# Layer normalization: groups of four chunks, or one running order of chunks

**Trace summary.** One profiled execution on the slowest core, in us unless ns is written; L12 is line 12 of the kernel. 1 busy time (PEld: TensorE's weight loads), 2 busy tenths in 40 slices (PEclk: granted clock), 3 DMA queues, 4 the chain that ended last, 5 costly groups with the idle time before them and its releaser, 6 DMA issues. The chain is left out here.

```text
span 8410.1 us, 96905 instructions
## 1 busy us (share of the span) xinstructions
PE 7060.8 (84%) x27744; PEld 3568.5 (42%) x27744; DVE 6722.0 (80%) x8419; ACT 5247.1 (62%) x6758; POOL 3545.4 (42%) x1678
## 2 busy tenths in 40 slices
PE   6899989987889989997859999999777777777769
PEld 2333333333333333332438999998433322222244
DVE  6999999996999999996755556555588888888854
ACT  2555555553555555553624555555499999999955
POOL 2999999991999999994000000000000000000004
PEclk9999999999899999998979999999799999999988
DMA  2333333220333333231012333322100000000000
GB/s 70 109 105 105 107 109 109 100 102 3 109 110 107 106 107 107 103 109 35 1 57 52 52 53 52 52 53 48 41 1 1 1 1 1 1 1 1 1 0 21
DMA packets 223771, 484.23 MB, mean 58 GB/s; under 512 B 21785, under 2 KB 95769, under 8 KB 221601
## 3 DMA queue, kind: packets, MB, share of 16 engines
q1 hardware_dynamic: 223424, 480.13, 19.2%
HBM read 461.17 MB, written 18.87 MB: 57 GB/s over the span
## 5 line engine op out<-in xcount | busy, mean ns | idle before, releaser
L588 DVE TENSOR_TENSOR_SCAN h_b<-ps_da_b,state_b,dbx_b 128x512 f32<-128x512 f32 x2048 | 2484.6, 1271 | 14.9 <-PE ps_y_b L416 13.9
L624 POOL TENSOR_TENSOR h_b<-h_b,c_all_b 128x1024 f32<-128x1024 f32 x1024 | 2392.2, 2355 | 100.5 <-ACT state_b L486 99.9
L499 ACT ACTIVATE ps_da_b<-delta_b,neg_a_b 128x512 f32<-128x512 f32 x2048 | 1403.7, 690 | 1509.4 <-DVE h_b L588 1497.8
L416 PE MATMUL ps_y_b<-h_b,common_sb 128*128 128x512 f32 x4096 | 2116.9, 655 | 137.3 <-ACT y_b L491 128.7
L2277 POOL TENSOR_TENSOR gpart<-glate 128x256 f32<-128x256 f32 x64 | 46.3, 724 | 4415.3 <-ACT glate L2232 4412.7
L416 PEld LDWEIGHTS ps_y_b<-h_b,common_sb 128*128 128x128 f32 x4096 | 792.1, 205 | 1447.3 <-issue 1256.0
L1890 ACT ACTIVATE u_tok<-u_tok 128x4096 f32<-128x4096 f32 (+13 forms) x427 | 1272.9, 3052 | 19.5 <-DVE u_tok L1964 19.2
L1964 DVE TENSOR_SCALAR u_tok<-g_rep,f_bias 128x1024 f32<-128x1024 f32 (+17 forms) x1708 | 992.3, 646 | 216.6 <-PE ps_s L1933 215.1
L1671 DVE TENSOR_TENSOR v_lo<-s_ps_v,v_hi 128x512 fp32r<-128x512 f32 x1024 | 693.1, 692 | 572.8 <-ACT v_hi L1642 569.8
L1642 ACT ACTIVATE v_hi<-s_ps_v 128x512 fp32r<-128x512 f32 x1024 | 613.1, 599 | 661.1 <-PE s_ps_v L1578 602.5
L1933 PE MATMUL ps_s<-u_tok,w 128*32 128x512 f32 (+11 forms) x6152 | 685.4, 559 | 369.5 <-ACT u_tok L1890 369.5
(11 more groups left out here) (332 smaller groups left out, 9468.7 us busy)
## 6 DMA issues: line engine op xcount, KB each, us to landing
c_all_b<-bc_rows SPq DMA_DIRECT2D x512, 512.0 KB, 3.6
b_all_b<-bc_rows SPq DMA_DIRECT2D x384, 256.0 KB, 3.4
phi_in<-phi_table SPq DMA_DIRECT2D x256, 256.0 KB, 4.8
spectrum<-x_spec SPq DMA_DIRECT2D x32, 256.0 KB, 4.6
spec_in<-spectrum SPq DMA_DIRECT2D x64, 128.0 KB, 2.7
xt<-in_x_cm_dram SPq DMA_DIRECT2D x4, 1024.0 KB, 7.8
x_spec<-in_m_plus_dram SPq DMA_DIRECT2D x4, 1024.0 KB, 7.1
x_spec<-in_m_minus_dram SPq DMA_DIRECT2D x4, 1024.0 KB, 9.1
```

What stands on the lines that cost most here:

```text
L416: pe.matmul(ps_y[:, half, :], cm("ident"), h[H_AT[n]][:, half, :], start=(n == 0), stop=(n == NS - 1)).then_inc(y_summed, 1)
L499: act.activation(da[half][:, :], delta[s][:, half, :], ACT.Exp, scale=neg_a[:, k, half, n:n + 1]).then_inc(da_ready, 1)
L588: dve.tensor_tensor_scan(h[r][:, half, order], da[half][:, order], dbx[n % NR][:, half, order], state[:, k % 2, half, n:n + 1], ALU.mult, ...
L624: pool.tensor_tensor(h[H_AT[n]][:, :, :], h[H_AT[n]][:, :, :], halves(c_all[n // NQ % NR][:, n % NQ, :], 2), ALU.mult).then_inc(hc_ready, 2)
```

**Old kernel.**

| what | value |
|---|---|
| time, median of 3 | 8423.62 us |
| profiled execution: its own time, its span | 8412.51 us, 8410.1 us |
| mean granted TensorE clock | 0.937 |
| TensorE, VectorE, ScalarE busy, share of the span | 84%, 80%, 62% |
| n2a: first matmul 4058.6, last product's start 4096.5 and 0.7 | 38.6 us |
| n2f: 4293.8 to 4334.6 and 0.7 | 41.5 us |
| n3a: 5952.8 to 5993.5 and 0.7 | 41.5 us |
| n3f: 8107.2 to 8145.1 and 0.7 | 38.6 us |
| in a norm, per instruction: difference, product | 0.682, 0.693 us |
| in a norm: square, logarithm, exponential | 0.630, 0.670, 0.629 us |

**Task.**

```python
def _ln_t(v, eps=1e-5):
    m = jnp.mean(v, axis=-1, keepdims=True)
    s = jnp.var(v, axis=-1, keepdims=True)
    return (v - m) / jnp.sqrt(s + eps)
...
t = t + _L2_attn_ref(_ln_t(t), ...)
t = t + _L2_ffn_ref(_ln_t(t), ...)
t = t + _L3_attn_ref(_ln_t(t), ...)
t = t + _L3_ffn_ref(_ln_t(t), ...)
```

**Change tried.** The loop is written out as straight code. Each engine takes one chunk after another, with its later steps on earlier chunks between: TensorE does the mean of chunk t and the variance of t-2; ScalarE the square of t, the logarithm of t-2 and the exponential of t-3; VectorE the difference of t and the product of t-3. The waits that guard the four buffers are now given for each chunk.

```diff
--- before.py
+++ after.py
@@ -911,7 +911,7 @@
 def layer_norm(nc, xt, cm, u, name):
 
 
-    G = 4
+    G, AHEAD = 4, 2
     with ExitStack() as ctx:
         p = Place(nc, ctx)
         d = [p.sb(f"{name}_d{s}", [P, CH]) for s in range(G)]
@@ -926,52 +926,58 @@
         ln_ready = p.sem(name + "_ln_ready")
         rstd_ready = p.sem(name + "_rstd_ready")
         u_ready = p.sem(name + "_u_ready")
+        def chunk(t):
+            return slice(t * CH, (t + 1) * CH)
+
         with nc.Block() as block:
             @block.tensor
             def _(pe):
-                with pe.Fori(0, NC // G) as i:
-                    for s in range(G):
-                        t = i * G + s
-                        pe.matmul(psm[s][:, :], cm("ones128"), xt[:, bass.ds(t * CH, CH)],
-                                  start=True, stop=True).then_inc(mean_ready, 1)
-                    for s in range(G):
-                        t = i * G + s
-                        pe.wait_ge(sq_ready, t + 1)
-                        pe.matmul(psv[s][:, :], cm("ones128"), sq[s][:, :],
-                                  start=True, stop=True).then_inc(var_ready, 1)
+                for t in range(NC + AHEAD):
+                    if t < NC:
+                        if t >= G:
+                            pe.wait_ge(d_ready, t - G + 1)
+                        pe.matmul(psm[t % G][:, :], cm("ones128"), xt[:, chunk(t)], start=True, stop=True).then_inc(mean_ready, 1)
+                    v = t - AHEAD
+                    if v >= 0:
+                        pe.wait_ge(sq_ready, v + 1)
+                        if v >= G:
+                            pe.wait_ge(ln_ready, v - G + 1)
+                        pe.matmul(psv[v % G][:, :], cm("ones128"), sq[v % G][:, :], start=True, stop=True).then_inc(var_ready, 1)
 
             @block.scalar
             def _(act):
                 act.preload_act_table_set(LN_SET)
-                with act.Fori(0, NC // G) as i:
-                    for s in range(G):
-                        t = i * G + s
+                for t in range(NC + AHEAD + 1):
+                    if t < NC:
                         act.wait_ge(d_ready, t + 1)
-                        act.activation(sq[s][:, :], d[s][:, :], ACT.Square).then_inc(sq_ready, 1)
-                    for s in range(G):
-                        t = i * G + s
-
-                        act.wait_ge(var_ready, t + 1)
-                        act.activation(lv[s][:, :], psv[s][:, :], ACT.Ln, bias=cm("eps")).then_inc(ln_ready, 1)
-                        act.wait_ge(ln_ready, t + 1)
-                        act.activation(lv[s][:, :], lv[s][:, :], ACT.Exp, scale=-0.5).then_inc(rstd_ready, 1)
+                        if t >= G:
+                            act.wait_ge(var_ready, t - G + 1)
+                        act.activation(sq[t % G][:, :], d[t % G][:, :], ACT.Square).then_inc(sq_ready, 1)
+                    v = t - AHEAD
+                    if 0 <= v < NC:
+                        act.wait_ge(var_ready, v + 1)
+                        if v >= G:
+                            act.wait_ge(u_ready, v - G + 1)
+                        act.activation(lv[v % G][:, :], psv[v % G][:, :], ACT.Ln, bias=cm("eps")).then_inc(ln_ready, 1)
+                    if 1 <= v <= NC:
+                        act.wait_ge(ln_ready, v)
+                        act.activation(lv[(v - 1) % G][:, :], lv[(v - 1) % G][:, :], ACT.Exp, scale=-0.5).then_inc(rstd_ready, 1)
 
             @block.vector
             def _(dve):
-                dve.sem_inc(u_ready, LAST)
-                with dve.Fori(0, NC // G) as i:
-
-                    dve.wait_ge(u_ready, i * G + LAST)
-                    for s in range(G):
-                        t = i * G + s
+                BACK = G - 1
+                for t in range(NC + BACK):
+                    if t < NC:
                         dve.wait_ge(mean_ready, t + 1)
-                        dve.tensor_tensor(d[s][:, :], xt[:, bass.ds(t * CH, CH)], psm[s][:, :],
-                                          ALU.subtract).then_inc(d_ready, 1)
-                    for s in range(G):
-                        t = i * G + s
-                        dve.wait_ge(rstd_ready, t + 1)
-                        dve.tensor_tensor(u[:, bass.ds(t * CH, CH)], d[s][:, :], lv[s][:, :],
-                                          ALU.mult).then_inc(u_ready, 1)
+                        if t >= G:
+                            dve.wait_ge(u_ready, t - G + 1)
+                            dve.wait_ge(sq_ready, t - G + 1)
+                        dve.tensor_tensor(d[t % G][:, :], xt[:, chunk(t)], psm[t % G][:, :], ALU.subtract).then_inc(d_ready, 1)
+                    w = t - BACK
+                    if w >= 0:
+                        dve.wait_ge(rstd_ready, w + 1)
+                        dve.tensor_tensor(u[:, chunk(w)], d[w % G][:, :], lv[w % G][:, :], ALU.mult).then_inc(u_ready, 1)
+
 
 
 def linear_attention(nc, xt, cm, wc, u):
```

**Predicted.** It took a closed ScalarE-VectorE loop, 3.44 us paid every chunk, to bound each norm: about 8 us, 11 turns and 6 us of tail make 52 us, +13.5 us four times, 8423.6 + 54 = 8478 us, range 8458 to 8496.

**Outcome.** The edit cost 0.54% of the run time.

The changed kernel took 8475.02 us (median; 8463.56 to 8478.4) against 8423.62 us: ratio 1.0054, 95% interval 1.0043 to 1.0065, so 36 to 55 us slower. The interval is as wide as that because single executions scatter, by 12 us from lowest to highest in the one kernel and by 15 us in the other, also in code that the change doesn't touch: in the six profiles of this case the first norm began between 4058.6 and 4077.3 us, behind the same instructions.

A forecast was written before the change was run, and what follows sets the result against it.

The forecast's parts named there:

- the drain: In each norm, the last product, next differences and squares empty the pipeline once a group of four, 9.05 us a group.
- TensorE isn't on this chain: In each norm, TensorE runs two chunks ahead, so it isn't on the loop that every chunk pays.
- The turn of 3.44 us: Loop between ScalarE and VectorE in each norm: five start-to-start steps sum to 3.44 us a chunk against 2.26 before.
- Difference to square: From the start of VectorE's difference to the start of ScalarE's square: 0.72 us of the loop.
- square to logarithm: On ScalarE, from the start of the square to the start of the logarithm: 0.53 us of the loop.
- logarithm to exponential: On ScalarE, start to start: 0.6 us of the loop, 0.70 with the dependence that falls away.
- exponential to product: From the start of ScalarE's exponential to the start of VectorE's product: 0.76 us of the loop.
- product to difference: On VectorE, start to start: 0.83 us; it held a loop's branch before, and 0.7 instead would take 6 us off.
- A norm of 52 us: Each norm: about 8 us until difference 4, 11 turns of 3.44, about 6 us of tail; before 38.6 or 41.5 us.
- 54 us in all: Whole kernel: +13.5 us in each of four norms, +54 us on 8423.6 us.
- Difference t+1 stands behind product t-3: On VectorE, program order and the four d buffers both hold difference(t+1) behind product(t-3), which closes the loop; no separate size.
- The way to the other side: VectorE runs ahead, ScalarE's 1.84 us pitch gives 33.5 us a norm, 8403 us; chance of faster by over 0.2%: 0.03.

**Why the prediction was right.**

The main cause of the slower time: in the new order every chunk passes through one closed chain over two engines, ScalarE's exponential of chunk t-3, VectorE's product of t-3, VectorE's difference of t+1, ScalarE's square of t+1, its logarithm of t-1 and its exponential of t-2. A turn of that chain takes 3.26 us, against 9.05 us for a group of four before, 2.26 us a chunk. Eleven turns a norm at 1.00 us more each are an estimated 44 us in four norms, and the four norms together grew by 43.9 us, from 160.1 to 204.0. The chain was cut in two independent places, and each time the 3.26 us became 1.71 us: with the square moved to the end of ScalarE's turn the kernel took 8395.91 us, and with the product one chunk further back (and a fifth buffer, which that needs) 8387.65 us, against 8475.02 us as changed. Writing the loop out while the groups of four stayed took 8421.86 us, no different from before, and both cuts of the chain kept the waits for each chunk. So the order is shown to be the cause, and straight code and the waits for each chunk are shown not to be.

Point by point:

- *That the drain was paid once a group and would now be paid once a chunk.* Right; the waits show it: VectorE waited for the exponential 24.2 us in a norm, against 15.1 before, and ScalarE for the difference 20.0 us, against 6.7.
- *That TensorE isn't on this chain.* Right: VectorE waited for the means only at the start, 2.8 us. With the chain cut it became the limit: its two products a chunk, four matmul instructions in the trace, follow without a gap and take the whole 1.71 us.
- *The turn of 3.44 us.* Too long by 0.18 us against the 3.26 measured. Difference to square (0.72), square to logarithm (0.54 for 0.53) and logarithm to exponential (0.57 for 0.6) held. Two terms were mis-sized: exponential to product measured 0.65, not 0.76, and product to difference 0.78, not 0.83. Both had been read from the looped form. With the groups of four written out they measured 0.67 and 0.72, so 0.09 and 0.11 us of them belonged to the loop's form. The 0.78 us of the changed kernel is 0.06 more than that 0.72, though in both the difference waits for the product's end; no run separates what adds it.
- *The pitch of independent activations.* The logarithm lasts 0.67 us and the exponential behind it starts after 0.57 us when it works on another chunk, where the one that needed its result started after 0.70 us. The Trainium skill ("ScalarE: Activation LUTs", section "What ACT_TABLE_LOAD costs") states that activations back to back overlap by about 93 ns; the trace agrees, with 0.10 us, and the dependent pair of before has no such overlap.
- *A norm of 52 us.* The norm was 49.8 us where the clock starts high: 7.9 us until the difference of chunk 4, the fifth (forecast 8), 11 turns of 3.26 us, 6.1 us of tail (forecast 6). The difference is all in the turns, 11 x 0.18 = 2 us.
- *54 us in all.* The norms grew by 43.9 us, ten less than forecast: 8 of the ten are the turns, and the rest is small, most of it in the two norms that start at the low clock, which grew by 10.9 and 10.5 us. The median moved by 51.4 us, and that it came so near to 54 is luck. A kernel's median less its four norms as profiled is 8263.5 us before and 8271.0 us with the change, and 8258 to 8268 us in the four experiments, whichever order they run; so the 7.5 us beyond the norms are of the size by which kernels differ in code that none of them changes, and the interval of 36 to 55 us holds the 43.9.
- *Difference t+1 stands behind product t-3 in program order and because there are four d buffers.* Both are there, but they don't weigh the same. A fifth buffer alone took only some 2 us off a norm (8461.25 us in all): difference t+1 no longer waited for the product's end, but still stood behind it. Program order closes the chain by itself; the buffers only add the wait for the product's end, 0.17 us a turn, and with four of them the product can't go one chunk further back, as the difference would wait for a product that stands behind it.
- *The way to the other side: the chain doesn't bind, ScalarE sets a pace of 1.84 us, 8403 us.* In the changed kernel the chain bound. Where it was cut the pace was TensorE's 1.71 us, which the prediction didn't weigh, a norm took 31.5 and 31.2 us instead of 33.5, and the totals were 8395.91 and 8387.65 us.

**What to carry to other kernels.**

When a group is turned into a running order, write down for each pair of engines what the first instruction of the next turn needs: if the last instruction of engine A's turn feeds B, and B's next feeds the first of A's next turn, the whole chain is paid each turn, however many stages the pipeline has. Put the instruction that depends on the other engine behind those that don't, or let the other engine run one turn further ahead; here five lines moved on ScalarE, without a buffer more, turned 3.26 us a chunk into 1.71. Count buffers only after that: one more bought 0.18 us a turn while the order was wrong.

**What the runs showed of the hardware.**

The looped and the written-out form of the same order differ at the hand-over between engines: exponential to product 0.76 us in the loop (whose waits compare with a register) and 0.67 us straight, product to the next difference 0.83 us and 0.72 us; a norm became 1.2 to 2.0 us shorter. No branch lies between the exponential and its product, so the first 0.09 us isn't the branch's; how the rest divides wasn't tried.

Part of the difference is TensorE's clock. In each of the four looped norms one group of eight variance matmuls took 5.40 us where the others took 3.60 to 3.70, and in these groups the clock was granted at 0.50, 1.2 GHz, for some 2.5 us (4310.5 to 4313.0 in norm n2f); the group of chunks that it fell into took 9.5 us instead of 9.05. TensorE had waited 1.9 us for the squares just before, but groups with the same wait kept the full clock. Written out, where that wait was 1.6 to 1.7 us, every such group took 3.60 to 3.70 us, and the granted clock of the norms was 0.99, 0.93, 0.92 and 1.00, against 0.96, 0.87, 0.87 and 0.96 in the loop. Each form has one profile, so it isn't shown that the loop brings the fall.
